# A GNN stack on eight cores: the order of the engines' queues in layer 1 and in the last layer

## What was changed

Only the order of calls in four queues changes; every call is kept. TensorE (first two hunks): the first pair's `output0` goes ahead of the second pair's `hidden0`, its `h2_transposes`, `project_conv` and `project_dist` ahead of the second pair's transposes; in the last layer `h4_transposes`, then `first_transpose` with `project3`, then `first_project` form three groups between the second pair's taps. VectorE (third), ScalarE (fourth) and GpSimd (fifth) follow in layers 0 and 1.

```diff
@@ -781,21 +781,21 @@
             hidden0_transposes(0, 0, 1)
             hidden0_transposes(0, 1, 0)
             hidden0_transposes(0, 1, 1)
+            output0(0, 0)
+            output0(0, 1)
             hidden0(1, 0)
-            output0(0, 0)
             hidden0(1, 1)
-            output0(0, 1)
+            h2_transposes(0, 0)
             hidden0(1, 2)
-            h2_transposes(0, 0)
+            h2_transposes(0, 1)
             hidden0(1, 3)
             constants3()
+            project_conv(0)
+            project_dist(0)
             hidden0_transposes(1, 0, 0)
             hidden0_transposes(1, 0, 1)
-            h2_transposes(0, 1)
-            project_conv(0)
-            project_dist(0)
+            hidden0_transposes(1, 1, 0)
             output0(1, 0)
-            hidden0_transposes(1, 1, 0)
             hidden0_transposes(1, 1, 1)
             conv2_odd(0, 1)
             conv2_odd(0, 2)
@@ -872,27 +872,27 @@
             conv2_even(1, 8)
             messages(1, 0)
             output2(0)
-            h4_transposes(0, 0)
             conv2_sum(1, 0)
-            h4_transposes(0, 1)
             conv2_sum(1, 1)
             fuse(0)
+            h4_transposes(0, 0)
+            h4_transposes(0, 1)
             messages(1, 1)
-            project3(0, 0)
             conv2_sum(1, 2)
-            project3(0, 1)
             conv2_sum(1, 3)
-            first_transpose(0)
             gate_r_h2(1)
             conv2_sum(1, 4)
-            first_project(0)
+            first_transpose(0)
+            project3(0, 0)
+            project3(0, 1)
             gate_hn(1)
             conv2_sum(1, 5)
             gate_r_nmp(1)
+            first_project(0)
+            gather(1)
             conv2_sum(1, 6)
             gate_z_early(1)
             conv2_sum(1, 7)
-            gather(1)
             conv2_sum(1, 8)
             gate_n_nmp(1)
             last_r(JOINT)
@@ -1380,20 +1380,20 @@
             hidden0_scale(0, 1)
             agg_low(1)
             split_conv1()
-            hidden0_bias(1, 0)
             batch_norms()
             residual0(0, 0)
             norm2(0, 0)
-            hidden0_bias(1, 1)
             residual0(0, 1)
             norm2(0, 1)
+            hidden0_bias(1, 0)
             norm2_apply(0, 0)
+            hidden0_bias(1, 1)
+            norm2_apply(0, 1)
+            split_dist()
             hidden0_bias(1, 2)
-            norm2_apply(0, 1)
             hidden0_bias(1, 3)
-            split_dist()
+            h2_low(0)
             hidden0_scale(1, 0)
-            h2_low(0)
             conv2_low()
             hidden0_scale(1, 1)
             y1_low(0)
@@ -1725,22 +1725,22 @@
             squares(0, 3)
             silu(0, 0, 0)
             silu(0, 0, 1)
-            agg_high(1)
             silu(0, 0, 2)
             silu(0, 0, 3)
+            agg_high(1)
             silu(0, 1, 0)
             silu(0, 1, 1)
             silu(0, 1, 2)
             silu(0, 1, 3)
+            conv2_high()
             squares(1, 0)
-            conv2_high()
             squares(1, 1)
+            h2_high(0)
             squares(1, 2)
             squares(1, 3)
-            h2_high(0)
+            conv1_out(0)
             silu(1, 0, 0)
             silu(1, 0, 1)
-            conv1_out(0)
             silu(1, 0, 2)
             silu(1, 0, 3)
             dist_squares(0)
@@ -1930,12 +1930,12 @@
             constants3_in()
             rms(0, 0)
             rms(0, 1)
-            conv2_sums()
-            rms(1, 0)
             rstd2(0, 0)
             rstd2(0, 1)
+            rms(1, 0)
             rms(1, 1)
             conv2_low_even()
+            conv2_sums()
             conv2_sums_low()
             rstd2(1, 0)
             xc_base(0)
```

## The computation

```python
h = relu(layernorm(x)); agg = eps * h + adj @ h
x = x + silu(rmsnorm(agg @ W1 + b1) * rms_w) @ W2 + b2        # layer 0, hidden 512

h = relu(layernorm(x))                                         # layer 1
y = relu(bn1(conv1d(h, conv1_w)))                              # one tap
x_conv = relu(bn2(conv1d(y, conv2_w, pad=8)) + h)              # 17 taps
s = h @ w_se.T + b_se; A = exp(-squared_distances(s)) * adj
x_nmp = A @ relu(h @ w_msg.T + b_msg)
x = x + gru(input=[x_conv, x_nmp], state=h)                    # w_ih, w_hh, three gates

h = relu(layernorm(x))                                         # layer 2: joints 0 to 24 alone
x[joints] += sum over 5 groups of norm_w[g] * gcn(gcn(h[group]))

h = relu(layernorm(x)) @ W.T + b                               # layer 3
u = adj * exp(h @ a1 + (h @ a2).T + ab); x = x + (u / u.sum(rows)) @ h
```

## Baseline

| | before |
|---|---|
| time, median of 3 (lowest to highest) | 136.75 us (135.77 to 138.09) |
| profiled execution: its time / span of its slowest core | 137.52 / 135.7 us |
| spans of the 8 cores | 132.4 to 135.7 us |
| busy on the slowest core: TensorE, its weight loads | 110.5, 94.5 us |
| busy: VectorE, ScalarE, GpSimd | 79.4, 54.6, 37.7 us |

### Profiler output for the unedited kernel

One profiled execution on the slowest core, in us unless ns is written; L12 is line 12 of the kernel. 1 busy time (PEld: TensorE's weight loads), 2 busy tenths in 40 slices (PEclk: granted clock), 3 DMA queues, 4 the chain that ended last, 5 costly groups with the idle time before them and its releaser, 6 DMA issues.

```text
span 135.7 us, 2056 instructions; the slowest of 8 cores (132.4 to 135.7 us)
## 1 busy us (share of the span) xinstructions
PE 110.5 (81%) x715; PEld 94.5 (70%) x715; DVE 79.4 (59%) x236; ACT 54.6 (40%) x121; POOL 37.7 (28%) x70
## 2 busy tenths in 40 slices
PE   6744796796643699986997999699969989899890
PEld 6743685695542399966896888598858756697680
DVE  0616577566644575499665476866352293758443
ACT  4011574672225655182316824421237343214630
POOL 8632629004365000875100000241423003004200
PEclk9999689689655557997799999999999999999997
DMA  3699999300000000000000000000000000010102
GB/s 86 164 330 310 324 332 336 109 2 0 0 0 0 0 2 0 5 0 0 0 0 0 0 5 0 0 5 5 0 0 0 0 0 0 5 39 0 39 5 77
DMA packets 2682, 7.39 MB, mean 54 GB/s; under 512 B 432, under 2 KB 1328, under 8 KB 2416
## 3 DMA queue, kind: packets, MB, share of 16 engines
q1 hardware_dynamic: 2672, 7.26, 16.6%
HBM read 6.74 MB, written 0.52 MB: 54 GB/s over the span
## 4 chain that ended last, share of the span: by engine, by line
PE 57%; DVE 20%; DMA 6%; ACT 6%; issue 4%; POOL 3%; SPq 2%; DVEq 0%; ACTq 0%
DMA x_all<-in_dram 6%; PE pD L423 4%; PE pB L358 4%; PE pB L360 3%; PE pB L359 3%; PE pA L413 3%; DVE hb L1081 3%; PE pD L358 3%; PE pB L755 2%; PE pD L360 2%; PE pD L359 2%; PE pB L530 2%; PE pB L423 2%; PE pB L517 2%; DVE st L1023 2%
## 5 line engine op out<-in xcount | busy, mean ns | idle before, releaser
L1883 POOL TENSOR_TENSOR ve<-mv,epsln 128x1 f32<-128x1 f32 (+1 forms) x6 | 1.2, 208 | 44.2 <-DVE mv L1028 44.2
L1023 DVE BATCH_NORM_STATS2 st<-x_all 128x6 f32<-128x128 f32 x20 | 4.6, 280 | 7.1 <-DMA x_all<-in_dram 7.1
L1533 ACT ACTIVATE hsq<-hb 128x512 bf16<-128x512 f32 x8 | 5.0, 628 | 7.3 <-DVE hb L1076 7.1
L413 PE MATMUL pA<-kst,hb 128*128 128x128 f32 x24 | 4.8, 360 | 3.8 <-DVE hb L1081 3.8
L413 PEld LDWEIGHTS pA<-kst,hb 128*128 128x128 f32 x24 | 4.0, 193 | 4.1 <-DVE hb L1081 4.1
L423 PEld LDWEIGHTS pD<-in_s,hb 128*128 128x128 f32 x32 | 5.4, 261 | 1.9 <-issue 1.9
L423 PE MATMUL pD<-in_s,hb 128*128 128x128 f32 x32 | 5.7, 352 | 1.2 <-ACT hb L1540 1.2
L1540 ACT ACTIVATE hb<-pA,vec 128x256 f32<-128x256 f32 x12 | 4.9, 477 | 2.9 <-PE pA L413 2.9
L1081 DVE TENSOR_SCALAR hb<-hb,srs 128x512 f32<-128x512 f32 x8 | 5.6, 740 | 0.7 <-POOL srs L1908 0.7
L374 PE MATMUL pB<-ones 128*128 128x128 f32 x28 | 5.1, 362 | 1.0 <-DVE ones L951 1.0
L1869 POOL TENSOR_TENSOR cs_lo<-l,cs_hi 128x1024 fp32r<-128x1024 f32 x1 | 2.4, 2370 | 12.4 <-ACT cs_hi L1507 12.4
(11 more groups left out here) (415 smaller groups left out, 354.5 us busy)
## 6 DMA issues: line engine op xcount, KB each, us to landing
tail_s<-in_dram SPq DMA_DIRECT2D x1, 1280.0 KB, 17.4
raw_c<-in_dram SPq DMA_DIRECT2D x1, 1088.0 KB, 12.2
adjT_all<-in_dram SPq DMA_DIRECT2D x2, 512.0 KB, 7.4
prep_s<-in_dram SPq DMA_DIRECT2D x1, 740.5 KB, 14.5
gate_s<-in_dram SPq DMA_DIRECT2D x1, 576.0 KB, 12.9
x_all<-in_dram SPq DMA_DIRECT2D x2, 256.0 KB, 5.7
in_s<-in_dram SPq DMA_DIRECT2D x1, 512.0 KB, 7.6
out_dram<-x_all SPq DMA_DIRECT2D x4, 128.0 KB, 1.7
```

The lines of the kernel that those rows point to most:

```text
L413: i = nc.tensor.transpose(bank_tr(p, half, k)[:, ((c % 2) * 2 + t) * P:((c % 2) * 2 + t + 1) * P], hb[p][:, 2 * half + t, c * P:c * P + P] ...
L1023: i = v.bn_stats(ln_st[k][0:n, q, :], tile)
L1533: s(hsq[:], hb[p][:, q, :], ACT.Square, accum_out=ssq[p][:, q:q + 1]).then_inc(done["hsq"], 1)
```

## A guess before measuring

From 27 to 52 us order and latency, not TensorE's load, were taken to bound the kernel. 136.75 - 5.1 (early layers) - 0.8 (last layer) = 130.9, plus a few tenths for new waits: 131.2 us, range 128.8 to 133.9.

## On the chip

Run time went down by 6.2%.

The changed kernel takes 127.97 us (median of 4, 127.42 to 128.37) against 136.78 us: a ratio of 0.9376, 95% interval 0.9309 to 0.9444. That is 8.8 us less, outside the predicted range of 128.8 to 133.9 us, on the fast side. The ratio leaves out a slow execution of the kernel before (138.09 us) and compares averages, so it is not the quotient of the two medians. The profiled execution took 127.83 us, with a span of 126.0 us on its slowest core.

The account below looks back on a forecast made before the run.

Parts of the forecast that it names:

- order of layers 0 and 1: From 27 to 52 us: output products and h2 transposes first give a lead of 5.1 us that should reach the last layer.
- last layer in three groups: Last layer: TensorE's 1.05 us wait for ScalarE's transposed h4 goes; counted as 0.8 us, since the joints' projection moves later.
- GpSimd's weight sum behind the RMS roots: Layers 0 and 1, losing case: it helps hold up the second pair's h2; 138 us, slower by over 2% at 0.04.
- new waits: Whole kernel: a few tenths of a us likely lost at them, taking the sum from 130.9 to 131.2 us.
- part of the lead given back: Second pair's output0: ScalarE's squares, h2 and convolution output precede its silu; start 47.63 becomes 43.5, so 4.1 us remain.
- the lead at the projection: First convolution's projection, layer 1: starts near 37 instead of 43.57 us, 6.5 us on the path that sets the end.
- the 1 us that it counted: Second pair's output0, 3.75 us at the low clock: fewer idle spells should give about 1 us back.

## Afterwards

### Why the prediction was right in two terms and wrong in the total

Predicted were 131.2 us, with a range of 128.8 to 133.9; measured were 127.97. The main cause of the 8.8 us gained is the order of layers 0 and 1 on TensorE, VectorE and ScalarE: with the old order of calls in the last layer the changed kernel took 128.95 us, and with the old order in layers 0 and 1 as well 134.01 us, a difference of 5.06 us. The reason that the time fell out of the range is a second cause, a collision between GpSimd and VectorE that the prediction did not see. Below, the sum is GpSimd's addition of the second convolution's even and odd weights: it is early where the kernel before has it, and late where the changed kernel has it.

| step | predicted | measured, and by what |
|---|---|---|
| order of layers 0 and 1 on TensorE, VectorE, ScalarE (and of GpSimd's roots) | 5.1 us | 5.06 us: 134.01 us for the kernel before with the late sum, 128.95 us for the changed kernel with the old last layer |
| last layer in three groups | 0.8 us | 0.98 us by the medians, 0.8 by the ratios: with that hunk undone, 128.95 us against 127.97 |
| GpSimd's weight sum behind the RMS roots | nothing, or a loss | 2.6 us gained: the kernel before with this one call moved took 134.01 us against 136.59; put back in the changed kernel, it cost 3.15 us |
| new waits | a few tenths lost | not measured apart; they stand in the first row: in the changed kernel TensorE waits 2.00 us for VectorE and then 1.99 us for ScalarE around the second pair's output products, where the kernel before waits 1.71 us for VectorE and 1.16 us for ScalarE |

The two kernels of the first row differ in the order of layers 0 and 1 alone. The three parts, 2.58, 5.06 and 0.98 us, add to 8.6 us, but that is no check: each step ends where the next begins, and the rest to 8.8 us is the difference between two sets of runs of the kernel before (136.78 and 136.59 us). Taken the other way round, with the sum early in both kernels, the order is worth 4.5 us (136.59 - 131.12 - 0.98) and the sum 3.15. So the parts depend on each other by half a microsecond.

**The step that failed** is the sum of terms: it left out GpSimd's queue. The prediction named the moved weight sum only as a thing that might hold up the second pair. It did not ask what that call had been running beside. In the kernel before the sum began at 21.44 us, 0.07 us ahead of VectorE's two scalings of hb (the hidden values of layer 0, divided by their RMS), which then took 2.96 us instead of 0.88; TensorE waited 2.06 us for them, and behind the wait the granted clock fell to 1.2 GHz on five of the eight cores: from 23 to 30 us it was 0.76 on average there and 1.00 on the other three. The half clock was a cost of its own: with the sum early in the changed kernel and the wait filled with idle products, 32 output products took 3.74 us instead of 5.80 on the slowest core and the kernel 1.6 us less, about half of what the early sum costs.

The Trainium skill, page "SBUF — State Buffer", section "Who interferes with whom", states that copies, casts and tensor_scalar in a two-port mode share a port pair with GpSimd, and that whichever issues first holds it for its whole instruction while the other blocks. The traces agree: GpSimd's sum ended at 23.79 us, the two scalings need 0.88 us alone, and an estimate by that rule ends them at 24.67; they ended at 24.47. No run here shows the mode in which the scalings ran. The same section counts a tensor_tensor with both inputs in SBUF among those that contend with GpSimd's reads; here the addition of the output's bias to x, such an operation of VectorE, took 1.97 us beside the moved sum and 0.69 us without it.

**The order of layers 0 and 1** was sized about right in total, 5.1 us against 5.06 or 4.5, and partly by luck, with errors that offset each other. The prediction had the first pair's h2 (the normalized input of layer 1) transposed sooner because its output products come first, with part of the lead given back because ScalarE does the first pair's h2 and convolution output ahead of the second pair's silu. The table gives the median over the cores, from the first transposes of layer 0 (us), for the kernel before, the same with the late sum alone, the same with TensorE's idle spells filled too, the changed kernel with the early sum, and the changed kernel:

| start of | before | late sum alone | late sum and short fills | changed, early sum | changed |
|---|---|---|---|---|---|
| first output product | 5.7 | 3.7 | 3.7 | 4.4 | 2.4 |
| first transposes of h2 | 13.5 | 10.9 | 10.9 | 11.8 | 8.8 |
| projection of the first convolution | 21.9 | 18.9 | 17.8 | 15.6 | 12.6 |
| second pair's output product | 25.9 | 22.9 | 21.2 | 20.6 | 17.6 |
| first tap | 30.9 | 27.6 | 23.8 | 24.3 | 19.8 |
| first tap on the sums | 45.5 | 42.3 | 40.1 | 39.4 | 36.5 |

The last two rows are the first of the second convolution's 17 taps and the first on the sum of even and odd columns. With the sum early in both kernels, the lead at the projection is 21.9 - 15.6 = 6.3 us, where the prediction had 6.5. At the second pair's output product it is 25.9 - 20.6 = 5.3 us, not 4.1: the prediction let ScalarE's new order give back too much. The clock gave back less there than the 1 us that it counted, since that product still took 3.0 to 3.5 us instead of 3.75 on seven cores; that the lead is 6.6 us at the first tap comes in good part from four transposes that the change moved ahead of the product. Then half a microsecond goes back, up to the taps on the sums.

**New waits** stand in the changed kernel, larger than a few tenths, and they too come from collisions. On all eight cores GpSimd's last RMS root took 1.55 us instead of 0.81, beside VectorE's low halves of the second convolution's odd taps (from 34.24 us on); the second pair's scalings behind it took 2.07 us instead of 0.88, and the low half of the first convolution's output 1.80 instead of 0.73, beside GpSimd's low halves of the even taps. The collision is read from the overlap in time. TensorE waited 2.00 us for these scalings, because the change put their transposes ahead of the second pair's output product. ScalarE's squares for the distances waited 3.08 us for VectorE, where they had waited 0.91, and on the slowest core TensorE then waited 1.99 us for ScalarE and took 3.65 us instead of 1.95 for 16 output products, at the low clock. What these collisions cost the whole kernel no run tells, as none moved the low halves.

**The clock** was part of the order's gain and not the whole: with the sum late and TensorE's idle spells filled by products that nothing reads, the order otherwise as before, the granted clock from 36 to 44 us was 1.00 instead of 0.50 and the kernel 1.8 to 2.4 us faster, where the order gave 5.06. The prediction had counted 1 us for it in the changed kernel, where a half-clock spell is left: on six of its eight cores the granted clock is 0.88 on average from 36 to 50 us. The Trainium skill, page "TensorE: Matmul & The Clock Gate", section "What's actually happening", has a gate that sets the clock by how busy the array has been lately; the filled spells agree with it.

**The last layer** went as predicted: with the old order TensorE's wait of 1.05 us for ScalarE's copy of the transposes was back, and 0.98 us with it by the medians.

### What to carry to other kernels

When a call moves in a queue that looks idle, ask what it ran beside before and what it will run beside after; the same operation with a mean three times too high in one place (2.96 us against 0.87 for two scalings) is the sign. Look for it in the new order too: the changed kernel lost one collision and got others (2.07 us instead of 0.88 for two scalings). A wait of 2 us on TensorE is paid twice when its clock falls behind it, here about 1.5 us for the wait and 1.6 for the clock. Of a hand-woven queue, undo each part of the change on its own, and one of them in both kernels: the same call was worth 2.6 us in the one and 3.15 in the other, which tells how far the parts may be added.

### What the runs showed of the hardware

TensorE's busy time does not tell its clock: 6.77 busy of 10 us went with a granted clock of 0.50 from 40 to 50 us in the kernel before, 6.80 of 10 with 1.00 from 30 to 40 us in the changed one. The same 16 output products took 3.75 us at the low clock and 1.95 us at the high one.

A fill had to be shorter than the wait. Fills of 2.17 to 3.37 us in waits of 1.2 to 2.1 us held the clock and gained nothing that could be measured (133.49 us against 134.01); fills of 1.05 to 1.95 us brought 132.22.

A wait of the same length does not always bring the clock down: with the sum early in the changed kernel TensorE waited 2.0 to 2.7 us on every core, and the clock behind it fell on six cores and stayed at 1.00 on two.

A collision slowed GpSimd as well: its sum of 128x1024 took 2.35 us at 21.44 us, where it came first, and 2.86 us at 39.22 us, where VectorE's operation of 38.04 us (1.80 us, 128x552) was already running.
